# Routing the first expert's blocks ahead of the full routing, with the gate on raw rows

## What was changed

The gate from raw rows, two blocks found early.

TensorE transposes the raw rows as they land, and the gate product of all four batches adds into one bank (the gate's columns are shifted by batch within a padded tile). The logits get the group mean times the gate's column sum subtracted; the positive factor 1/deviation is not applied to them, only to the gap between the two best. A token goes to expert 0 if fewer than two of its other logits are larger; from this count alone the first two blocks of expert 0 are found and their raw rows gathered from x, with mean and 1/deviation found beside them, and normalised in the block. The full top-two, ranks, table and places are computed behind this, while TensorE runs blocks 0 and 1. ScalarE normalises the full rows instead of VectorE; GpSimd makes two of the four low parts of w13 and both of w2 for expert 0. Expert 0 has at least two blocks. Gate, mask and VectorE's order:

```
+            def gate_product(b):
+                at = GATE_AT - b * E
+                for k in range(KD):
+                    pe.wait_ge(gxT_sb, KD * b + k + 1)
+                    last = nc.tensor.matmul(xT_ps[k * HD:(k + 1) * HD, :], gate_sb[:, k, at:at + HD], gate_xT[b][:, k, :],
+                                            start=(b == 0), stop=(b == BATCH - 1))
+                last.then_inc(gate_done, 1)
...
+            step(nc.vector.tensor_tensor(lg[:, :, :].rearrange("p (b q) e -> p b q e", q=QUARTERS),
+                                         y_ps[:, 0:TILES * E].rearrange("p (q b e) -> p b q e", b=BATCH, e=E),
+                                         mean_gate[:, :, None, :].to_broadcast([P, BATCH, QUARTERS, E]), ALU.subtract))
+            step(nc.vector.tensor_tensor(score[:, :, 1:E], lg[:, :, 1:E], lg[:, :, 0:1].to_broadcast([P, TILES, E - 1]), ALU.is_gt))
+            step(nc.vector.tensor_reduce(above, score[:, :, 1:E], axis=AX.X, op=ALU.add))
+            nc.vector.tensor_scalar(first_mask, above, float(TOP_K), None, ALU.is_lt).then_inc(first_mask_ok, 1)
...
+            def first_places(n, half):
+                t = slice(half * TILES // 2, (half + 1) * TILES // 2)
+                wide = [P, TILES // 2, P]
+                nc.vector.tensor_tensor(first_place[:, n, t], first_slot_row[:, n, None, :].to_broadcast(wide),
+                                        first_slot[:, t, None].to_broadcast(wide), ALU.is_equal).then_inc(first_place_ok, 1)
...
+            def normalise_rows(n):
+                dve.wait_ge(row_in, 16 * (n + 1))
+                flush()
+                nc.vector.tensor_scalar(block_row[:, :], block_row[:, :], row_stats[:, n, 2:3], row_stats[:, n, 3:4],
+                                        ALU.subtract, ALU.mult).then_inc(row_normed, 1)
...
+            first_places(0, 0)
+            first_places(0, 1)
+            first_places(1, 0)
+            take_first(0)
+            first_places(1, 1)
+            first_low(1)
+            take_first(1)
+            normalise_rows(0)
...
+            top(lg, 0, 6, pick1)
+            xT_low(0)
...
+            first_low(3)
...
+            dve.wait_ge(low_by_pool, 2)
+            dve.wait_ge(low_by_vector, 2)
+            dve.sem_inc(w13_ok, KD)
+            normalise_rows(1)
+            find_block(0)
+            hide(0)
+            xT_low(1)
+            find_place(0)
+            weigh_picks()
+            flush()
+            expand_weights(0)
+            find_block(1)
+            find_place(1)
+            flush()
+            expand_weights(1)
...
+            hT_low(0)
             take_ids()
+            hide(1)
```

GpSimd:

```
+            def first_low(k):
+                pool.wait_ge(w13_hi_ok, k + 1)
+                nc.gpsimd.tensor_tensor(w13_lo[:, k], w13_raw[:, k], w13_hi[:, k].bitcast(f32), ALU.subtract).then_inc(low_by_pool, 1)
...
+            first_low(0)
+            pool.wait_ge(first_row_ok, 1)
+            gather(first_row[:, 0:1], x_tokens)
+            first_low(2)
+            pool.wait_ge(first_row_ok, 2)
             pool.wait_ge(xT_done, 1)
+            gather(first_row[:, 1:2], x_tokens)
+            pool.wait_ge(first_found, 2)
+            for half in range(2):
+                first_w2_low(half)
```

TensorE, the first two blocks:

```
             next_rows(0)
+            pe.wait_ge(xT_ok, 1)
+            pe.wait_ge(low_by_pool, 1)
+            up_chunk(0)
+            pe.wait_ge(low_by_vector, 1)
+            up_chunk(1)
+            pe.wait_ge(mask_ready, 1)
...
+            pe.wait_ge(low_by_pool, 2)
+            up_chunk(2)
+            pe.wait_ge(low_by_vector, 2)
+            up_chunk(3)
+            next_rows(1)
+            turn_hidden(0)
+            pe.wait_ge(xT_ok, 2)
+            for k in range(KD):
+                up_chunk(k)
+                if k == KD - 2:
+                    find(0)
+            find(1).then_inc(values_done, 1)
+            down(0, 2)
+            pe.wait_ge(values_ok, 1)
+            next_rows(2)
+            turn_hidden(1)
+            later_blocks(pe, lambda e, g: None, body, lambda e, g: None)
```

More of the change, by code:

```diff
@@ L15 @@
 KF = F // P
+HALF = KF // 2
 GROUP = SEQ // 32
@@ L18 @@
 EPS = 1e-5
-MAX_BLOCKS = (TOP_K * TOKENS + E * (P - 1)) // P
-COLUMNS = MAX_BLOCKS + 3
+FIRST_BLOCKS = 2
+MAX_BLOCKS = (TOP_K * TOKENS + E * (P - 1)) // P + 1
+COLUMNS = MAX_BLOCKS + 2
+GATE_AT, GATE_WIDTH = 24, 56
+FOUND = 6
+FINDINGS = 3
 PARTS_OF_WEIGHT = 2
@@ L281, in experts_part @@
         fetch = sb("fetch", [P, 1], i32)
-        gate_sb = sb("gate_sb", [P, KD, HD])
+        gate_sb = sb("gate_sb", [P, KD, GATE_WIDTH])
+        with ExitStack() as early:
+            found = early.enter_context(nc.sbuf_tensor("found", [P, BATCH, QUARTERS, FOUND], f32r))
+            row_stats = early.enter_context(nc.sbuf_tensor("row_stats", [P, FIRST_BLOCKS, 4], f32))
         logits_T = sb("logits_T", [P, SEQ])
-        pick_expert = sb("pick_expert", [P, E])
+        pick_expert = sb("pick_expert", [P, HD])
         early_w2 = w2_raw[:, :, :].rearrange("p k n -> p (k n)")
@@ L312, in experts_part @@
         thresholds = sb("thresholds", [P, TILES])
-        eq, score, pick1, pick2, lg2, mask, slot = (
-            hidden[:, n * P:(n + 1) * P].rearrange("p (i e) -> p i e", e=E) for n in range(7))
+        eq, score, pick1, pick2, lg2, mask, slot, lg = (
+            hidden[:, n * P:(n + 1) * P].rearrange("p (i e) -> p i e", e=E) for n in range(8))
         both_picks, both_slots = (hidden[:, n * P:(n + 2) * P].rearrange("p (j i e) -> p j i e", j=TOP_K, e=E) for n in (2, 0))
@@ L361, in experts_part @@
         logits = sem("logits")
+        first_mask_ok = sem("first_mask_ok")
+        first_ranks = sem("first_ranks")
+        first_place_ok = sem("first_place_ok")
+        first_found = sem("first_found")
+        first_row_ok = sem("first_row_ok")
+        row_normed = sem("row_normed")
         ranks = sem("ranks")
@@ L410, in load_w2, with later_blocks @@
                .then_inc(w2_in[half], 16)
[L412 to L417, removed]
+        def later_blocks(eng, new_expert, body, after_first):
+            eng.wait_ge(table_ready, 1)
+            last = last_block_of(eng, table, 0)
+            with eng.If(last > FIRST_BLOCKS - 1):
+                with eng.Fori(FIRST_BLOCKS, last + 1) as g:
+                    body(0, g, False)
+            with eng.Fori(1, E) as e:
+                first = last_block_of(eng, table, e - 1) + 1
+                new_expert(e, first)
                 body(e, first, True)
@@ L438, in _ @@
             sp.wait_ge(normal_out, 16 * BATCH)
-            sp.wait_ge(logits, BATCH)
             sp.dma_start(taps_sb, taps).then_inc(taps_in, 16)
             sp.dma_start(mix_sb, mixT).then_inc(taps_in, 16)
-            for half in range(2):
-                load_w2(sp, 0, half)
-            sp.wait_ge(xT_done, 1)
+            sp.wait_ge(values_done, 1)
             with sp.Fori(1, E) as e:
@@ L504, in _, with gather @@
                                 allow_small_or_imprecise_dtypes=True))
+            step(nc.gpsimd.iota(first_slot_row, pattern=[[P, FIRST_BLOCKS], [1, P]], base=1, channel_multiplier=0,
+                                allow_small_or_imprecise_dtypes=True))
             step(nc.gpsimd.memset(restart[:, :, :], 1.0))
             nc.gpsimd.memset(restart[:, :, 0:1], 0.0).then_inc(consts, 1)
-            def gather(row):
+            def gather(row, source):
                 pool.indirect_dma_start(
-                    out=block_row[:, :], out_offset=None, in_=normal,
+                    out=block_row[:, :], out_offset=None, in_=source,
                     in_offset=bass.IndirectOffsetOnAxis(row.bitcast(u32), 0)).then_inc(row_in, 16)
@@ L561, in _, with copy_gate_xT @@
             act.dma_start(gate_sb[:, :, :], gate_wT).then_inc(gate_in, 16)
[L563 to L571, removed]
-                    act.wait_ge(gxT_ps, KD * b + k + 1)
[L573 to L581, removed]
-            for b in range(BATCH):
[L583 to L587, removed]
+            def copy_gate_xT(b):
+                for k in range(KD):
+                    act.wait_ge(gxT_ps, KD * b + k + 1)
+                    nc.scalar.activation(gate_xT[b][:, k, :], gate_banks[k], ACT.Copy).then_inc(gxT_sb, 1)
+            for b in range(BATCH):
+                copy_gate_xT(b)
+            act.wait_ge(gate_done, BATCH)
+            nc.scalar.activation(logits_T[:, :], xT_ps[:, :], ACT.Copy).then_inc(logits_T_ok, 1)
+            act.wait_ge(rooted, 1)
+            nc.scalar.activation(spread[:, 1, :], spread[:, 0, :], ACT.Sqrt).then_inc(rooted, 1)
             def split_w13(e, g0, chunks=range(KD)):
@@ L630, in weigh_y, with silu_of, normalise, body @@
                                      scale=row_value[:, bass.ds(g + 1, 1)]).then_inc(y_ok, 1)
[L632 to L636, removed]
+            def silu_of(g):
                 act.wait_ge(up_done, KD * (g + 1))
-                if not isinstance(g, int):
```

(227 more changed lines are left out.)

248 lines of the change are left out of this document (104 added, 144 removed).

## The program it belongs to

```
x = x + moe(gn(x))                    # x: 4 x 512 tokens of 512 values
x = x + conv1(gn(x)); x = x + conv2(gn(x)); x = x + conv3(gn(x))

def gn(v):                            # 32 groups of 16 tokens, all lanes
    return (g - mean(g)) / sqrt(var(g) + 1e-5)

def moe(stm):                         # 8 experts, top 2, D = 512, F = 1024
    x = stm.reshape(2048, 512)
    logits = x @ gate_w.T
    top_logit, top_idx = top_k(logits, 2)
    gw = softmax(top_logit)
    for e in range(8):
        we = sum(where(top_idx == e, gw, 0))
        out += we * ((silu(x @ w1[e].T) * (x @ w3[e].T)) @ w2[e].T)
```

## The kernel as it stood

| what | before |
|---|---|
| time, median of 3 runs | 1033.18 us (1031.49 to 1034.88) |
| span of the profiled execution (its own time) | 1033.0 us |
| TensorE busy | 992.5 us, 96% |
| VectorE / ScalarE / GpSimd busy | 498.2 / 323.2 / 255.8 us |
| TensorE busy in 0 to 10 us, 10 to 20 us | 0.56 us, 6.51 us |
| VectorE busy in 30 to 40, 40 to 50, 50 to 60 us | 5.72, 9.52, 6.59 us |
| granted TensorE clock in 60 to 70 us (1.00 in all other slices up to 160 us) | 0.83 |
| share of TensorE in the chain that ended last | 75% |

### Its profile

The page is one execution under the profiler, slowest core; times in us unless marked ns, Lnnn a source line. Parts: engine busy times, 40 slices in busy tenths (PEclk is TensorE's granted clock), DMA queues, the critical chain, the costliest instruction groups (busy, mean ns, idle before and its releaser), DMA issues.

```text
span 1033.0 us, 14467 instructions
## 1 busy us (share of the span) xinstructions
PE 992.5 (96%) x5077; PEld 829.1 (80%) x5078; DVE 498.2 (48%) x660; ACT 323.2 (31%) x437; POOL 255.8 (25%) x359
## 2 busy tenths in 40 slices
PE   4989999999999999999999999968999999999998
PEld 3568888888888888888887888857988898889787
DVE  6763263145136246116337155146733896489411
ACT  2613252144144144125235244122511222122223
POOL 1011112121112112111212111112534245424531
PEclk9999999999999999999999999998999999999999
DMA  9576118934971994981893994975467747674668
GB/s 371 234 263 206 22 30 334 392 107 180 393 259 28 397 393 128 409 303 28 335 389 129 396 376 138 406 222 169 143 204 169 219 143 203 165 223 144 192 152 226
DMA packets 98786, 238.12 MB, mean 231 GB/s; under 512 B 10048, under 2 KB 64576, under 8 KB 83840
## 3 DMA queue, kind: packets, MB, share of 16 engines
q1 hardware_dynamic: 90528, 214.54, 57.6%
q0 software_dynamic: 8080, 23.07, 9.5%
q10 hardware_dynamic: 144, 0.07, 0.0%
HBM read 129.91 MB, written 111.94 MB: 234 GB/s over the span
## 4 chain that ended last, share of the span: by engine, by line
PE 75%; DMA 8%; DVE 6%; issue 5%; SPq 4%; ACT 1%; POOL 0%; ACTq 0%; DVEq 0%; POOLq 0%
PE gate_ps L1020 15%; PE up_ps L1020 15%; PE y_ps L1007 10%; PE head_ps L1598 6%; PE head_ps L1594 6%; PE head_ps L1595 6%; PE y_ps L1010 5%; DMA w_raw<-in_w13T 4%; PE hT_ps L1032 2%; SPq L460 2%; DMA ring<-filters 1%; PE xT_ps L997 1%; DMA rowed<-acc 1%; PE head_ps L1613 1%; PE head_ps L1614 1%
## 5 line engine op out<-in xcount | busy, mean ns | idle before, releaser
L1020 PE MATMUL gate_ps<-front 128*128 128x512 f32 x560 | 176.4, 396 | 2.2 <-DVE xT_lo L867 1.5
L1020 PE MATMUL up_ps<-front 128*128 128x512 f32 x560 | 173.2, 390 | 0.0
L1594 PE MATMUL head_ps<-split,ring 128*128 128x256 f32 (+1 forms) x459 | 158.9, 346 | 4.0 <-DMA ring<-filters 2.4
L1598 PE MATMUL head_ps<-split,ring 128*128 128x256 f32 (+1 forms) x459 | 155.3, 338 | 2.2 <-DVE split L1396 2.2
L1595 PE MATMUL head_ps<-split,ring 128*128 128x256 f32 (+1 forms) x459 | 153.8, 335 | 0.0
L882 DVE TENSOR_TENSOR hidden<-silu,up_ps 128x1024 f32<-128x1024 f32 x35 | 42.7, 1221 | 228.7 <-ACT silu L641 228.7
L1020 PEld LDWEIGHTS up_ps<-front 128*128 128x128 f32 x560 | 105.4, 188 | 22.3
L1020 PEld LDWEIGHTS gate_ps<-front 128*128 128x128 f32 x560 | 102.6, 189 | 22.8 <-DVE front L831 1.8
L528 POOL DMA_INDIRECT acc<-y_row,put x35 | 67.4, 1927 | 214.4 <-ACT y_row L629 214.4
L641 ACT ACTIVATE silu<-gate_ps 128x1024 f32<-128x1024 f32 x35 | 35.9, 1024 | 267.5 <-PE up_ps L1020 267.5
L1007 PE MATMUL y_ps<-w_hi,hT_hi 128*128 128x512 f32 x280 | 112.2, 401 | 1.2 <-ACT hT_hi L623 1.2
(11 more groups left out here) (198 smaller groups left out, 1435.1 us busy)
## 6 DMA issues: line engine op xcount, KB each, us to landing
filters<-rows SPq DMA_DIRECT2D x56, 1568.0 KB
w_raw<-in_w13T SPq DMA_DIRECT2D x32, 1024.0 KB, 16.4
ring<-filters SPq DMA_DIRECT2D x15, 1536.0 KB, 6.6
w_raw<-in_w2T SPq DMA_DIRECT2D x16, 1024.0 KB, 6.0
ring<-filters SPq DMA_DIRECT2D x144, 64.0 KB, 4.1
ring<-filters SPq DMA_DIRECT2D x12, 768.0 KB, 4.8
ring<-filters SPq DMA_DIRECT2D x15, 384.0 KB, 3.7
ring<-filters SPq DMA_DIRECT2D x9, 512.0 KB, 4.0
```

The costliest lines, as they stand in the source:

```text
L1020: last = nc.tensor.matmul(o[:, n, :], a[:, k, :], b[:, k, t, n * 512:(n + 1) * 512], start=(k == 0 and a is xT_hi and b is w13_hi), stop=( ...
L1594: nc.tensor.matmul(place, kernel_hi, x_hi, start=(u == 0 and a == 0), stop=False)
L1598: nc.tensor.matmul(place, kernel_hi, x_lo, start=False, stop=False)
```

## Forecast, written ahead of the run

TensorE's gapless expert blocks were taken as the bound, so only their start counts: block 2 near 74 us without collisions or near 84 with 10 us lost, against 96.67. The likeliest gain, 18 us, gave 1015 us, range 1007 to 1024.

## Measured

Run time stayed within half a per cent, up by 0.36%.

The change made the kernel slightly slower: 1037.07 us, median of 10 runs (1034.55 to 1041.72), against 1033.12 us before (1031.49 to 1037.19), a ratio of 1.0036 with a 95% interval of 1.002 to 1.0053. The profiled execution took 1039.35 us, with a span of 1037.3 us.

The account below looks back on a forecast made before the run.

Parts of the forecast that it names:

- the start of the expert blocks: TensorE's expert blocks follow without a gap, so only a change in when that stream starts can reach the kernel's end.
- the first rows would be gathered far earlier: Ahead of block 0: first rows found near 29 us, with most of 17 us of ranks and one-hots out of the way.
- 36 to 42 us for this product: Block 0's first up product on TensorE was forecast at about 36 to 42 us, against 61.31 before.
- The cost of a GpSimd low part: One two-input 128x2048 low part on GpSimd was estimated at 2.4 to 4.7 us.
- The mutual hold-up: GpSimd's low parts and VectorE's work on tiles in the same memory: if they collide, 10 us go back, block 2 near 84.
- the 18 us taken as the likeliest gain: Whole kernel: 18 us was the likeliest gain, giving 1015 us; faster was given a chance of 0.92.
- a start without a collision: Expert blocks, if nothing collides: block 1 starts near 52 us and block 2 near 74, against 96.67 before.
- a cold TensorE: At block 0, a cold TensorE was to cost about 2 us, as it did before.
- block 2 wait for VectorE's routing only: Full routing still runs on VectorE behind block 0, and block 2 needs it; no other wait was named.
- The losing case of the forecast: GpSimd low parts and VectorE's routing block each other until block 2 starts after 100 us: about 1037 us; slower, chance 0.04.
- one gather in it, block 0's: Ahead of block 0's first up product: a gather of 3.5 us plus issue, from the earlier trace.
- The step that the stage behind is unchanged: After block 2, the trace stage was taken as unchanged by the change.

## Looking back

### Why the prediction was wrong

The forecast was 1015 us (1007 to 1024); the change took 1037.07 against 1033.12 us.

**The main cause.** GpSimd's low parts (what the rounded high part of a weight chunk leaves of it) and VectorE's short routing steps held each other up, in the chain that leads to the expert blocks: the first up product of block 0 came 17.4 us earlier than before, that of block 2 only 1.2. A step on 128x16 values that takes 0.17 us alone took 4.34 us beside a GpSimd low part, and three more took 3.42 to 4.50; the four took 16.6 us instead of 1.3. With all four low parts made by VectorE, and nothing else moved, the kernel took 1024.2 us, 12.9 us less than with the change. That VectorE's 9 us of extra work cost less than GpSimd's help is the plainest sign that the help was the loss.

**What was right.** That the start of the expert blocks is what the change can move, and that the first rows would be gathered far earlier: the gather moved from 55.56 to 33.74 us, the first up product from 61.31 to 43.96. The forecast had 36 to 42 us for this product; with the low parts made by VectorE it came at 39.23. The cost of a GpSimd low part was estimated at 2.4 to 4.7 us and measured 4.54 us. The mutual hold-up was named, and its sign was right.

**The step that failed: the 18 us taken as the likeliest gain.** They lie midway between a start without a collision (block 2 near 74 us, 22.7 us earlier than before) and one where GpSimd and VectorE hold each other up and 10 us go back (near 84). Block 2 started at 95.44 us. Of the 22 us by which the forecast missed, the runs give these shares. The hold-up had some 5 us in the 18 and cost 12.9, which is 8 of the 22. Block 2's gather was not in it and cost 5. The count without a collision was short by the remaining 9: with both collisions out the kernel gained 13.7 us instead of 22.7, and block 2 started at 81.54 us instead of near 74. Part of the 9 is that VectorE makes the low parts there, and part lies behind block 2; how much each is was not measured.

Two things in the hold-up were not foreseen. The forecast had 2 us for a cold TensorE once, at block 0. After the waits it came back at the lower clock at three further places (from 55.55, 67.43 and 95.44 us; 0.73 granted from 60 to 70 us, 0.66 from 90 to 100), where a pair of up products took 0.85 us instead of 0.45. And the forecast let block 2 wait for VectorE's routing only. In the changed kernel VectorE was through with it at 76.97 us and the list of rows was read off at 84.15, behind ScalarE's normalising and the store of the full rows, and behind TensorE's block 1; no run takes these out alone.

The losing case of the forecast gave about 1037 us, which is what was measured, but by chance: it had the two engines block each other until block 2 starts after 100 us, and block 2 started 1.2 us earlier than before.

**The step that was missing: block 2's gather.** The forecast has one gather in it, block 0's, at 3.5 us from the trace before, where it ran ahead of expert 1's weight loads (55.56 to 59.08 us, the loads from 60.19). Block 2's gather got no price. In the changed kernel 4 MB of these loads are issued from 84.38 us, just before block 2's rows are asked for at 85.70, and that gather took 6.82 us, with TensorE idle for 3.1 us at its end. With the loads held until the rows are transposed it took 3.45 us, and the kernel 1032.12 us, 5.0 us less than with the change.

With both, VectorE making the low parts and the loads held, the kernel took 1019.37 us, against 1033.04 for the kernel before in the same round. So the order of work that the change brings is worth 13.7 us, and the two collisions took 17.7. That 1019.37 lies inside the forecast's range does not confirm it: the forecast counted 22.7 us for a start without collisions.

**The step that the stage behind is unchanged** was wrong by a little, but in the profiles it makes most of the 4 us that the change lost: the expert part ended 0.6 us later than before and the convolutions took 3.7 us more, with 5.8 us of waits for filter loads instead of 2.4. All five profiles of kernels with the change have 4.5 to 6.0 us of these waits, the two without it 1.9 and 2.4; the convolutions as a whole are 2.5 us longer on average, with a scatter as large among single profiles. Padding the gate tensor alone in the kernel before gave a ratio of 1.0002 (0.9988 to 1.0016), and one more wait on SyncE, to give its program the old length, left the waits at 4.7 us. Neither the padding nor that length is the cause; what the cause is was not found.

The Trainium skill, in SBUF — State Buffer, section "Who interferes with whom", says that GpSimd shares a pair of ports with VectorE and that a VectorE operation with two SBUF inputs, or one in a two-port mode, and a GpSimd operation that reads SBUF shut each other out for a whole instruction. The trace agrees: the 128x16 step with two SBUF inputs took 4.34 us, the one with a PSUM input 0.17 us beside the same GpSimd operation. The Trainium skill, in GPSIMD Engine Reference, section "3.1 Elementwise — side-by-side cycle accounting", gives 4,497 ns for a GpSimd addition of 2,048 columns of fp32; the trace agrees: the low part, a subtraction of 2,048 columns, took 4.54 us.

### What to carry to other kernels

Work moved to GpSimd is not free for VectorE: lay each two-input GpSimd operation beside the VectorE steps of its window, and charge what is left of the GpSimd operation to the first step with two SBUF inputs, however small it is (0.17 us became 4.34 here); a 128x512 step with one tensor and two columns of scalars was held as well (3.42 us instead of 0.55). A short chain of tiny steps is the worst neighbour for it; here VectorE was faster doing the work itself. When a stage is moved earlier, look at which large loads its small gathers now meet, and hold these loads until the rows are in.

### What the runs showed of the hardware

Two GpSimd operations back to back (9.14 us) held two VectorE steps, one behind the other: two steps of 128x128 values, 0.29 us each alone, took 4.30 and 4.50 us. A gather of 128 rows took 3.40 to 3.45 us on quiet queues and 6.82 us beside 4 MB of weight loads. SyncE paused 1.2 us in the issue of one pair of filter loads (2.50 us instead of 1.28), in the same pair in the changed kernel and in the one with a further wait on SyncE (2.40 us), and not in the kernel before, which has shorter such pauses at other loads (1.87 us for a pair at 978.00).
